# Attention in a transformer block: all query and key projections ahead of the first row scores, another order of split-row stores and stack loads, value copies on ScalarE

## What was changed

- All twelve query and key items are projected first, then eight of the twelve value tiles, all ahead of the first row scores; the last four value tiles follow one by one after every third bank of row scores.
- ScalarE copies all the values out of PSUM, after the last second part, with a semaphore of its own (va_sb); the copies on VectorE are gone.
- The SyncE queue stores groups 0 and 1, loads the query half of stack 0, stores group 2, loads the key half of stack 0, stores groups 3 to 5, and then loads stacks 1 and 2. Before it stored groups 0 and 1, loaded stack 0, stored group 2, loaded stacks 1 and 2, and stored groups 3 to 5.
- The semaphore ld_shared0 of an earlier stage is merged into ld_share, with its counts.

```diff
@@ -56,8 +56,8 @@
 GB = BANKS // (B * AG)
 LEAD = 48
 TURN, SUM_STEP, SPREAD_STEP = 3, 8, 20
-QI = 2 * AG
-ITEMS = QI + TB
+QK = 2 * B * AG
+EARLY_V = 8
 NEG = -1.0e30
 
 E1, FE, FS = 16, 768, 384
...
@@ -420,11 +420,11 @@
             sp.wait_ge(y12_sb, 1)
             sp.wait_ge(h_img, 4)
             load(b2all[:], a["b2all"], ld_down0)
-            load(upw0, a["up0s"][0:P], ld_shared0)
-            load(upw1, a["up0s"][P:D + 1], ld_shared0)
+            load(upw0, a["up0s"][0:P], ld_share)
+            load(upw1, a["up0s"][P:D + 1], ld_share)
             for e in [E0] + list(range(E0)):
                 load(dnw[:, e].rearrange("p (k n) -> p k n", n=D),
-                     a["down0"][e].rearrange("(k p) n -> p k n", p=P), ld_shared0 if e == E0 else ld_down0)
+                     a["down0"][e].rearrange("(k p) n -> p k n", p=P), ld_share if e == E0 else ld_down0)
 
             def tile_weights(n):
                 e = sp.value_load(owner[0:1, n:n + 1], min_val=0, max_val=E0 - 1)
...
@@ -470,14 +470,14 @@
                     sp.dma_start(split_rows[G].rearrange("j p n -> p j n")[:, :, half * HALF:(half + 1) * HALF],
                                  parts[:, n % 4]).then_inc(split_out[n % 4], 16)
 
-            def load_stacks(G):
+            def load_stacks(G, sides=(0, 1)):
                 for n in (2 * G, 2 * G + 1):
                     sp.wait_ge(split_out[n % 4], 16 * (n // 4 + 1))
                 if G >= 3:
                     sp.wait_ge(st_ps, GB * (G - 2))
-                for w, stack in enumerate((stackQ, stackK)):
+                for w in sides:
                     for k, pair in enumerate(SLOTS):
-                        load(stack[AD * k:AD * (k + 1), G % 3],
+                        load((stackQ, stackK)[w][AD * k:AD * (k + 1), G % 3],
                              split_rows[G, pair[w]].rearrange("(w s r) n -> w r s n", w=2, s=4)[w], ld_stack[G % 3])
 
             def load_maxima(G):
...
@@ -487,12 +487,14 @@
                                  mxT[24 * j:24 * (j + 1)]).then_inc(m_rows, 16)
 
             store_split(0)
-            for G in range(1, AG):
+            store_split(1)
+            load_stacks(0, (0,))
+            store_split(2)
+            load_stacks(0, (1,))
+            for G in range(3, B * AG):
                 store_split(G)
-                load_stacks(G - 1)
-            load_stacks(AG - 1)
-            for G in range(AG, B * AG):
-                store_split(G)
+            load_stacks(1)
+            load_stacks(2)
             load_maxima(0)
             for G in range(1, B * AG):
                 load_maxima(G)
...
@@ -1022,20 +1024,14 @@
             v.memset(negd0[0:1, 0:1], 0.0).then_inc(masks, 1)
             dve.wait_ge(ld_qkv, 7 * 16)
 
-            def projected(item):
-
-                b, n = item // ITEMS, item % ITEMS
-                if n < QI:
-                    n += QI * b
-                    dve.wait_ge(part1, n + 1)
-                    if n >= 3:
-                        dve.wait_ge(part3, n - 2)
-                    v.scalar_tensor_tensor(out=rest[:, n % 3], in0=ps[:, item % 5, 0:HALF],
-                                           scalar=qscale[:, n // 2 % AG:n // 2 % AG + 1],
-                                           in1=parts[:, n % 4, 0], op0=ALU.mult, op1=ALU.subtract).then_inc(qkv_sb, 1)
-                else:
-                    dve.wait_ge(qkv_ps, item + 1)
-                    v.tensor_copy(va[:, b * TB + n - QI], ps[:, item % 5, 0:384]).then_inc(qkv_sb, 1)
+            def projected(n):
+
+                dve.wait_ge(part1, n + 1)
+                if n >= 3:
+                    dve.wait_ge(part3, n - 2)
+                v.scalar_tensor_tensor(out=rest[:, n % 3], in0=ps[:, n % 5, 0:HALF],
+                                       scalar=qscale[:, n // 2 % AG:n // 2 % AG + 1],
+                                       in1=parts[:, n % 4, 0], op0=ALU.mult, op1=ALU.subtract).then_inc(qkv_sb, 1)
 
             def invert(G):
                 dve.wait_ge(r_ps, G + 1)
...
@@ -1071,13 +1067,11 @@
                     dve.wait_ge(m_rows, 48 * G)
                 v.tensor_copy(mxT[:], ps[0:72, wide_bank("max", G)].bitcast(BF16)[:, 0:P]).then_inc(m_sb, 1)
 
-            for item in range(ITEMS):
-                projected(item)
+            for n in range(QK):
+                projected(n)
             for kind, n, _ in WIDE:
                 if kind == "row":
                     row_maximum(n)
-                    if n % 3 == 2 and n // 3 < ITEMS:
-                        projected(ITEMS + n // 3)
                     if n % GB == GB - 1:
                         maximum_parts(n // GB)
                 elif kind == "max":
...
@@ -1250,7 +1244,7 @@
             act.wait_ge(ld_qkv, 7 * 16)
 
             def second_part(n):
-                act.wait_ge(qkv_sb, n + 1 + TB * (n // QI))
+                act.wait_ge(qkv_sb, n + 1)
                 sc_.copy(parts[:, n % 4, 1], rest[:, n % 3]).then_inc(part2, 1)
 
             def spread(G):
...
@@ -1261,16 +1255,19 @@
                     sc_.copy(rec[:, half * HALF:(half + 1) * HALF],
                              ps[:, wide_bank("spread", G, half), 0:HALF]).then_inc(r_sb, 1)
 
-            for n in range(2 * B * AG):
-                item = n + TB * (n // QI)
-                act.wait_ge(qkv_ps, item + 1)
+            for n in range(QK):
+                act.wait_ge(qkv_ps, n + 1)
                 if n >= 4:
                     act.wait_ge(split_out[n % 4], 16 * (n // 4))
-                sc_.activation(parts[:, n % 4, 0], ps[:, item % 5, 0:HALF], ACT.Copy,
+                sc_.activation(parts[:, n % 4, 0], ps[:, n % 5, 0:HALF], ACT.Copy,
                                scale=qscale[:, n // 2 % AG:n // 2 % AG + 1]).then_inc(part1, 1)
                 if n >= 1:
                     second_part(n - 1)
-            second_part(2 * B * AG - 1)
+            second_part(QK - 1)
+            for t in range(T):
+                act.wait_ge(qkv_ps, QK + t + 1)
+                sc_.copy(va[:, t], ps[:, (QK + t) % 5, 0:384]).then_inc(va_sb, 1)
+
             def exponentials(c):
                 act.wait_ge(st_ps, c + 1)
                 at = c * CH % (NPB * S)
...
@@ -1458,7 +1455,7 @@
                     last.then_inc(dn_ps, 1)
 
 
-            pe.wait_ge(ld_shared0, 48)
+            pe.wait_ge(ld_share, 48)
             up(0)
             pe.wait_ge(picks, 1)
             picked = ps[:, 6, 0:T * E0].rearrange("p (t e) -> p t e", e=E0)
...
@@ -1540,21 +1537,26 @@
             pe.wait_ge(ld_qkv, 7 * 16)
             pe.wait_ge(masks, 3)
 
-            def project(item):
-                b, n = item // ITEMS, item % ITEMS
-                if item >= 5:
+            def bank_free(item):
+                if 5 <= item < QK + 5:
                     pe.wait_ge(qkv_sb, item - 4)
-                o = ps[:, item % 5, 0:384]
-                if n < QI:
-                    g, half = n // 2, n % 2
-                    w = slice(b * S + half * HALF, b * S + (half + 1) * HALF)
-                    mm(o, wq0[:, 0, g * P:(g + 1) * P], xT0[:, w], start=True, stop=False)
-                    mm(o, wq1[:, 0, g * P:(g + 1) * P], xT1[:, w], start=False, stop=True).then_inc(qkv_ps, 1)
-                else:
-                    t = b * TB + n - QI
-                    w = slice(t * P, (t + 1) * P)
-                    mm(o, xT0[:, w], wq0[:, 1], start=True, stop=False)
-                    mm(o, xT1[:, w], wq1[:, 1], start=False, stop=True).then_inc(qkv_ps, 1)
+                elif item >= QK + 5:
+                    pe.wait_ge(va_sb, item - QK - 4)
+
+            def project_qk(n):
+                bank_free(n)
+                o = ps[:, n % 5, 0:384]
+                b, g, half = n // (2 * AG), n // 2 % AG, n % 2
+                w = slice(b * S + half * HALF, b * S + (half + 1) * HALF)
+                mm(o, wq0[:, 0, g * P:(g + 1) * P], xT0[:, w], start=True, stop=False)
+                mm(o, wq1[:, 0, g * P:(g + 1) * P], xT1[:, w], start=False, stop=True).then_inc(qkv_ps, 1)
+
+            def project_v(t):
+                bank_free(QK + t)
+                o = ps[:, (QK + t) % 5, 0:384]
+                w = slice(t * P, (t + 1) * P)
+                mm(o, xT0[:, w], wq0[:, 1], start=True, stop=False)
+                mm(o, xT1[:, w], wq1[:, 1], start=False, stop=True).then_inc(qkv_ps, 1)
 
             def wide_free(kind, n, half=0):
 
...
@@ -1636,15 +1638,18 @@
                                   rwide[:, (3 * half + i) * P:(3 * half + i + 1) * P], ident[:])
                     last.then_inc(rT_ps, 1)
 
-            for item in range(ITEMS):
-                project(item)
+            for n in range(QK):
+                project_qk(n)
+            for t in range(EARLY_V):
+                project_v(t)
             for c in range(LEAD):
                 row_scores(c)
-                if c % 3 == 2 and c // 3 < ITEMS:
-                    project(ITEMS + c // 3)
+                if c % 3 == 2 and EARLY_V + c // 3 < T:
```

(12 more changed lines are left out.)

## The computation

```python
def _L1_attn_ref(x, w_qkv, b_qkv, scale, w_proj, b_proj):
    qkv = (x @ w_qkv + b_qkv).reshape(b, n, 3, h, d)
    q, k, v = qkv[:, :, 0], qkv[:, :, 1], qkv[:, :, 2]
    attn = jnp.einsum('bihd,bjhd->bhij', q, k) * scale[None, :, None, None]
    mask = jnp.zeros((n, n), dtype=bool).at[1:, 1:].set(jnp.eye(n - 1, dtype=bool))
    attn = jnp.where(mask[None, None], -jnp.inf, attn)
    attn = jax.nn.softmax(attn, axis=-1)
    out = jnp.einsum('bhij,bjhd->bihd', attn, v).reshape(b, n, c)
    return out @ w_proj + b_proj
```

## The kernel as it stood

| | |
|---|---|
| median of 3 runs | 1004.4 us (1003.25 to 1006.83) |
| the profiled execution | 1008.02 us, its span 1006.2 us |
| TensorE, matmuls | 836.5 us busy, 83% of the span |
| VectorE | 476.3 us, 47% |
| ScalarE | 296.2 us, 29% |
| GpSimd | 280.8 us, 28% |
| mean granted clock of TensorE | 0.886 |
| split_rows stores | 12 of 288 KB |
| split_rows loads | 72 of 96 KB |

### Profiler output for the unedited kernel

How to read it: one execution, slowest core, us unless ns; L and a number is a source line. 1 busy time by engine, 2 the same in 40 slices (tenths; PEclk the granted TensorE clock), 3 DMA queues, 4 the chain that set the end, 5 groups by cost and what they waited for, 6 DMA issues and landing times.

```text
span 1006.2 us, 15625 instructions
## 1 busy us (share of the span) xinstructions
PE 836.5 (83%) x5869; PEld 609.7 (61%) x5869; DVE 476.3 (47%) x1181; ACT 296.2 (29%) x643; POOL 280.8 (28%) x378
## 2 busy tenths in 40 slices
PE   2584799698799999968599999998898159999993
PEld 1162656657699999554244444443746159999993
DVE  5986447431111212553468877850579922222220
ACT  0000254211233333312205666777141012112120
POOL 7772101107000000542101233333222023344332
PEclk9965599789799999888767999999898669999997
DMA  8500700004366654315900333000170025567551
GB/s 199 174 3 1 210 26 0 1 5 149 111 182 176 183 173 132 98 40 106 153 24 2 50 49 49 2 1 4 34 274 1 0 79 161 178 212 211 172 164 13
DMA packets 76756, 95.65 MB, mean 95 GB/s; under 512 B 16907, under 2 KB 67581, under 8 KB 74635
## 3 DMA queue, kind: packets, MB, share of 16 engines
q1 hardware_dynamic: 67082, 81.97, 29.1%
q0 software_dynamic: 9600, 12.69, 5.4%
HBM read 77.42 MB, written 17.10 MB: 94 GB/s over the span
## 4 chain that ended last, share of the span: by engine, by line
PE 59%; DVE 14%; POOL 11%; DMA 5%; issue 5%; ACT 3%; SPq 2%; ACTq 0%; DVEq 0%; POOLq 0%
PE ps L1745 10%; PE ps L1499 7%; PE ps L1511 6%; PE ps L1755 6%; PE ps L1616 4%; PE ps L1581 4%; PE ps L1602 4%; POOL arena L566 3%; POOL arena L560 3%; DVE tidx L1104 2%; DVE tval L1103 2%; POOL sorted_x L591 2%; DVE arena L1106 2%; PE ps L1404 2%; PE ps L1405 2%
## 5 line engine op out<-in xcount | busy, mean ns | idle before, releaser
L1277 ACT ACTIVATE arena<-ps 128x512 f32<-128x512 f32 x216 | 112.5, 607 | 74.4 <-PE ps L1602 73.6
L1053 DVE TENSOR_REDUCE mxh<-ps 128x1 f32<-128x512 f32 x144 | 94.0, 682 | 25.5 <-PE ps L1584 21.7
L1581 PE MATMUL ps<-arena 96*128 96x512 bf16 (+1 forms) x288 | 89.5, 359 | 19.1 <-DVE mxh L1053 13.4
L1745 PE MATMUL ps<-arena 64*128 64x192 f32 x1152 | 100.1, 330 | 1.6 <-ACT arena L1313 1.6
L1745 PEld LDWEIGHTS ps<-arena 64*128 64x128 f32 x1152 | 95.4, 190 | 5.6 <-issue 3.5
L990 DVE TENSOR_SCALAR arena<-ps,arena 128x128 f32<-128x128 f32 x93 | 26.9, 345 | 126.4 <-PE ps L1499 126.4
L1602 PE MATMUL ps<-arena 99*128 99x512 bf16 (+1 forms) x288 | 81.4, 333 | 4.8 <-ACT arena L1277 2.4
L633 POOL TENSOR_SCALAR_AFFINE_SELECT arena<-arena 128x128 f32<-128x128 f32 (+1 forms) x144 | 42.2, 293 | 145.5 <-ACT arena L1277 145.5
L675 POOL DMA_INDIRECT out<-arena,slot_id x32 | 46.1, 1441 | 100.2 <-DVE arena L1143 92.7
L1499 PE MATMUL ps<-arena 64*128 64x128 f32 x1116 | 72.7, 283 | 0.0
L1499 PEld LDWEIGHTS ps<-arena 64*128 64x128 f32 x1116 | 66.9, 193 | 6.9 <-issue 6.9
(11 more groups left out here) (296 smaller groups left out, 1393.2 us busy)
## 6 DMA issues: line engine op xcount, KB each, us to landing
arena<-in_expert_up SPq DMA_DIRECT2D x16, 1152.0 KB, 5.3
arena<-in_up0t SPq DMA_DIRECT2D x31, 579.0 KB, 4.0
arena<-in_expert_down SPq DMA_DIRECT2D x16, 576.0 KB, 7.2
arena<-split_rows SPq DMA_DIRECT2D x72, 96.0 KB, 4.4
arena<-in_down SPq DMA_DIRECT2D x9, 576.0 KB
split_rows<-arena SPq DMA_DIRECT2D x12, 288.0 KB, 2.6
sorted_x<-zero SPq DMA_DIRECT2D x1, 2976.0 KB, 15.9
arena<-sorted_x SPq DMA_DIRECT2D x31, 96.0 KB, 1.9
```

The costliest lines, as they stand in the source:

```text
L1053: v.tensor_reduce(mxh[:, at:at + 1], x, AX.X, ALU.max).then_inc(s_max, 1)
L1277: sc_.activation(pbuf.rearrange("p a b -> p (a b)")[:, at:at + CH], ps[:, 2 + c % 3, :], ACT.Exp).then_inc(p_sb, 1)
L1581: last = mm(o, stackQ[0:SK, G % 3, s, i * P:(i + 1) * P], stackK[0:SK, G % 3, s, lo:hi], start=True, stop=not diag)
L1745: last = mm(ps[:, 2 * (u % 2) + hf, k * CAP:(k + 1) * CAP], ew[rows, e % 3, w], xgT[rows, e % 2, c], start=(c == 0), stop=(c == 2))
```

## Expected

One stall was taken as the loss before the column scores. Row scores at 486 us, then 10, 22 and 2 us, put column scores at about 520 against 532.6; 1004.4 - 12 = 992 us, range 985 to 999.

## Measured

Faster: a run takes 1.4% less time than it did.

The changed kernel takes 989.46 us (median of 4 runs, 986.50 to 995.18) against 1004.95 us (median of 4, 1003.25 to 1006.83): a ratio of 0.9857, 95% interval 0.9814 to 0.9899. That is 15.5 us less; the forecast was 12 less.

What follows compares the result with a forecast made beforehand.

Steps and rivals of the forecast that it cites:

- this stall: Ahead of the column scores: ScalarE idle 13.35 us until 499.30, stores queued behind 24 stack loads; the change takes it away.
- The other half of the reasoning: In the row scores: eight of twelve projections taken out; a step of three banks with one took 2.5 us.
- 14 us for the later start: Ahead of the first row score: added projections, split buffers waiting for stores; start at 486 us, 14 later.
- The start of the row scores: First row score estimated at 486 us, against 471.84 us before.
- The chain: Ahead of the row scores: twelve projections through four split buffers, each awaiting a landed store, then eight value projections, partly low clock.
- Four steps with a projection: In the row scores: the four steps still holding a projection cost 10 us.
- The other twelve steps: In the row scores: twelve steps without a projection at 1.85 us each, 22 us.
- The low clock inside the row scores: In the row scores: the low clock costs some 2 us.
- The loop behind the stretch: Behind the start of the column scores: loop unchanged, stacks 1 and 2 land in time, some 12 us stay saved.
- The way to a slower time: Last four split buffers wait for stores in series, row scores begin past 505, about 1010 us; chance of slower 0.03.

## Review

### Why the prediction was right, and which terms were off

**The main cause.** The kernel gains because the 24 loads of stacks 1 and 2 no longer stand ahead of the stores of image 1's split queries and keys in the SyncE queue. Before, they were issued from 478.58 us on, ScalarE waited 13.35 us for a store to land, and TensorE stood still with it for 11.34 us. It then worked at a granted clock of 0.50 for some 20 us more: five steps of three banks and a value projection took 3.8 to 4.4 us each, the one after them, at full clock, 2.12. By my estimate from these rows the stall and the low clock behind it cost about 10 us each. The forecast named this stall as the loss, and two runs show it from both sides. With those loads moved and nothing else, the stretch from the first projection to the first column score is 65.3 us, against 83.6 before and 65.8 with the whole change. With the whole change but the old order of the queue it is 86.3 us, and the kernel is slower than before (1012.7 against 1006.9 us on the same chip).

| kernel | first projection to first row score, us | to first column score, us | time, us (median) |
|---|---|---|---|
| before | 22.8 | 83.6 | 1004.95; 1006.91 measured with the last four |
| the whole change | 35.2 | 65.8 | 989.46 |
| before, only the loads of stacks 1 and 2 moved | 22.8 | 65.3 | 992.88 |
| the change with the old queue order | 55.7 | 86.3 | 1012.70 |
| the change, value copies on VectorE | 35.3 | 67.6 | 993.66 |
| the change, no value tiles ahead of the rows | 24.1 | 59.0 | 985.49 |

**The other half of the reasoning did not hold as a source of gain.** The forecast counted eight projections taken out of the row scores as a saving too, beside 14 us for the later start. It is one inside the row scores, but with eight more projections ahead of them the first row score comes 12.4 us later (35.2 against 22.8). The sum of both is nothing: 65.8 against 65.3 us with the loads moved alone. That 65.3 holds 2.4 us in which TensorE waits for the row maxima to land behind the late loads; but for them the rest of the change would show as a loss in this stretch. Not all of the rest is one: with the value tiles back among the row scores, and the query and key projections still ahead, the stretch is 59.0. So the eight early value tiles cost 6.8 us there.

**The sum, term by term.**
- The start of the row scores was put 37 us after the first projection (486 on the time axis of before). It came at 35.2. The chain was as described: split buffers waiting for stores (10.0 us of ScalarE's idle time in six waits, 3.8 at most), then value tiles at low clock.
- Four steps with a projection were put at 2.5 us each, 10 us, taken from steps of before. They took 2.07 each, 8.3. The old step also held a split rest on VectorE beside three maxima; a value tile copied by ScalarE leaves VectorE the maxima alone. With the copy back on VectorE a step took 2.25.
- The other twelve steps were put at 22 us and took 22.4 (491.1 to 513.4).
- The low clock inside the row scores was put at 2 us. It cost nothing that shows: the granted clock was 0.50 from about 497 us on, but steps without a projection are paced by VectorE, 1.80 us for three maxima.
- Together 71 us were forecast for the stretch and 65.8 came, so 17.8 were saved where 12 were forecast. The mechanism was right; the mis-sized terms are the start (1.8 us too late), the four value steps (1.7 too long) and the low clock (2 too dear).
- The loop behind the stretch takes 169.9 us in both kernels, as forecast, so nothing was given back.

**Not explained by the change.** The two profiled executions differ by 21.5 us, the medians by 15.5. Such spread goes with the mean granted clock. The four executions of the changed kernel took 986.50 and 986.51 us at 0.896 and 0.894, 992.41 at 0.890, 995.18 at 0.885. Of the 13 of the kernel before, three took 997 us at 0.895 to 0.897, the others 1004 to 1013 at 0.877 to 0.887. At the same clock, near 0.896, the two are thus only some 10.5 us apart (executions not measured together), so part of the 15.5 us hangs on the clock. Whether the kernel before escapes the 20 us at low clock in those of 997 us is open: none of them has a trace. What decides the clock of one execution was not tested.

**The way to a slower time.** The forecast named four late stores, each waiting as long as the one before the change. In the changed kernel no wait for a store passed 3.8 us. With the old queue order the row scores started 55.7 us after the first projection, which is 504.7 on the time axis of before, next to the 505 of the forecast, and the kernel did lose (1012.7 us, forecast 1010), but through two long waits, of 8.2 and 16.1 us, rather than four.

### What to carry to other kernels

When a kernel sends data out and back through DRAM, put the stores that free working buffers ahead of loads whose data is not wanted yet; a load issued early delays the stores behind it. A load issued too late can hold up the next small transfer instead, as the row maxima here, by 2.4 us. Before moving compute out of a loop to make the loop faster, add up both sides: the same work ahead of the loop delays its start. Such work is free only as far as it fills a wait that is there anyway. Here TensorE had about 6 us to fill while it waited for the first stack, and eight value tiles took 11 (24.1 us to the first row score without them, 35.2 with them). A low TensorE clock is hidden in a step that another engine paces (1.80 us at either level here), and not in one with long fp32 matmuls (4.16 us against 2.12).

### What the runs showed of the hardware

A store issued behind loads of the same queue was late twice over: it was issued late, and then took longer to land. In the chain of waits of the kernel before, in order of time (start, duration, what):

```profile
489.93 9.29 DMA split_rows<-arena
```

GpSimd had this store's data ready at 482.13 us (L610, 481.22 for 0.91), but the queue was issuing the 24 loads of 96 KB until 489.88, so the store went out 7.8 us late. It then took 9.29 us to land; the first stores took 2.3 us with nothing ahead (454.63 in the chain of waits of the changed kernel), and one behind the six loads of the key half took 5.4:

```profile
454.63 2.30 DMA split_rows<-arena
...
466.58 5.40 DMA split_rows<-arena
```

The Trainium skill, "DMA: Bandwidth & Descriptors", section "Queues, rings and completion order", says that on each DMA engine descriptors are consumed in ring order. The trace fits this: 2.30, 5.40 and 9.29 us rise with the loads ahead. The traces read here do not tell the single DMA engines apart.

How long TensorE stays at the lower of its two levels (0.50, 1.2 GHz, against 1.00, 2.4 GHz) after a pause differed more than I had expected. After the pause of 5 us ahead of the first row score of before, it rose at about 480 us, 8 us later; after the pause of 11 us at 490 it rose only at about 521, 20 us after TensorE took up work at 501.18, though in the stretch 514 to 520 TensorE was shown busy 6.00 of 6 us. With the old queue order in the changed kernel it rose at about 506, some 7 us after work began again at 499.12, and with no value tiles ahead of the row scores some 4 us after 478.21. The Trainium skill, "TensorE: Matmul & The Clock Gate", Part 1, says that the throttled state is the default and that activity releases it. The direction agrees with these rows; why it took 20 us in one of them was not tried.

What the low level costs stands in the timeline of before, TensorE alone: the end of the pause, then rows at which steps of three banks with a value projection begin.

```profile
501.18 0.61 PE L1581 MATMUL ps<-arena 96*128 96x512 bf16 x1 [11.34 <-DVE mxh L1053]
...
513.87 0.85 PE L1581 MATMUL ps<-arena 96*128 96x512 bf16 x2
...
518.03 0.85 PE L1581 MATMUL ps<-arena 96*128 96x512 bf16 x2
...
521.84 0.49 PE L1581 MATMUL ps<-arena 96*128 96x512 bf16 x2
...
523.96 0.38 PE L1581 MATMUL ps<-arena 96*128 96x512 bf16 x1
```

A step at the lower level took 4.16 us (513.87 to 518.03), one at full clock 2.12 us (521.84 to 523.96).
